# Row-quarter scores, two-pass column maxima and row numbers in PSUM in a four-layer cross-attention kernel

### What is the reference?

```python
# layer 0 (B = 8, 56 queries, 1500 keys, 16 heads of 8)
scores = jnp.einsum('bhqd,bhkd->bhqk', Q, K)
weights = jax.nn.softmax(scores, axis=-1)
x = jnp.einsum('bhqk,bhkd->bhqd', weights, V)
...
# layer 1
scores = jnp.einsum('bhqd,bhkd->bhqk', q, k) / jnp.sqrt(jnp.float32(D_K))
scores = jnp.where(mask == 0, jnp.float32(NEG), scores)
...
# layer 3 (16 heads of 64, 1500 + 56 keys)
xn = _layernorm(x, ln1_w, ln1_b)
latn = _layernorm(latents, ln2_w, ln2_b)
kv_input = jnp.concatenate([xn, latn], axis=1)
...
weight = jax.nn.softmax(weight.astype(jnp.float32), axis=-1).astype(weight.dtype)
```

### What was edited?

Layers 0 and 1: the scores of a pair of chunks are made as matmuls over 32 of the 128 rows (a row group holds the features of four heads) and 224 columns, two row groups alternating into two banks; the mask of layer 1 is laid out once per row group, in two parts. Layers 0, 1 and 3: the maxima over chunks become two tensor_reduce per unit, one over the first eight chunks into a spare slot of ST, one over the rest and that slot. Layer 3: mean and reciprocal deviation of the context rows are copied to PSUM, and the normalization of a batch becomes two tensor_tensor over all twelve chunks in place of twelve tensor_scalar; the small vectors of the column maxima and of the reciprocal sums lie in PSUM as well.

```diff
-MARKS = {0: 56, 1: 52, 3: 52}
+MARKS = {0: 20, 1: 16, 3: 16}
+FIRST = 8
+SLOTS = CH + 2
+RG = 32
+GW = 4 * NQ
...
+        RMX = TR[0:PAIR, 0, 504:508]
+        RDU = TR[0:PAIR, 0, 508:512]
+        ROWM = TR[0:CK, 1, UNIT:UNIT + CH]
+        ROWR = TR[0:CK, 1, UNIT + CH:UNIT + 2 * CH]
...
-            sp.dma_start(MI[:, :], A["mask_1x1xSxS2_ik1"][0, 0, :, :]).then_inc(S("mask_in"), 16)
+            for g in range(4):
+                for part in range(2):
+                    sp.dma_start(MI[RG * g:RG * (g + 1), part, :],
+                                 A["mask_1x1xSxS2_ik1"][0, 0, (NQ - RG) * part:(NQ - RG) * part + RG, :])\
+                      .then_inc(S("mask_in"), 16)
...
                 def score(ring, c, par, half):
...
+                    if c % 2:
+                        return
+                    two = [bank(ring), bank(ring)]
+                    for k in range(2):
+                        keys = slice((c + k) * CK, (c + k + 1) * CK)
+                        if layer == 1:
+                            for part in range(2):
+                                for i, o in enumerate(two):
+                                    g = 2 * half + i
+                                    pe.matmul(o[0:CK, k * GW:(k + 1) * GW], MM[RG * g:RG * (g + 1), part, keys],
+                                              I8[RG * g:RG * (g + 1), part, :], start=(part == 0), stop=False)
+                        for i, o in enumerate(two):
+                            g = 2 * half + i
+                            mm = pe.matmul(o[0:CK, k * GW:(k + 1) * GW], KTT[RG * g:RG * (g + 1), par, keys],
+                                           QP[RG * g:RG * (g + 1), par, GW * g:GW * (g + 1)],
+                                           start=(layer != 1), stop=True)
+                            if k:
+                                mm.then_inc(made, 1)
...
                     if layer == 3:
+                        dve.tensor_copy(ROWM, cmv[:, bass.ds(b * CH, CH), 0:1].rearrange("p c a -> p (c a)"))
+                        rows_in = cnt.mark(dve.tensor_copy(ROWR, crs[:, bass.ds(b * CH, CH)]))
                         dve.wait_ge(S("nat_in3"), 16 * (b + 1))
-                        for c in range(CH):
-                            ins = dve.tensor_scalar(
-                                NAT[:, c, :], NAT[:, c, :],
-                                cmv[:, bass.ds(b * CH + c, 1), 0:1].rearrange("p a s -> p (a s)"),
-                                crs[:, bass.ds(b * CH + c, 1)], ALU.subtract, ALU.mult)
-                        ins.then_inc(S("cn_ready"), 1)
+                        dve.wait_ge(chain, rows_in)
+                        dve.wait_ge(chain, cnt.mark(dve.tensor_tensor(
+                            NAT[:, :, :], NAT[:, :, :],
+                            ROWM.rearrange("p (c a) -> p c a", a=1).to_broadcast([CK, CH, D]), ALU.subtract)))
+                        dve.tensor_tensor(
+                            NAT[:, :, :], NAT[:, :, :],
+                            ROWR.rearrange("p (c a) -> p c a", a=1).to_broadcast([CK, CH, D]), ALU.mult)\
+                           .then_inc(S("cn_ready"), 1)
...
                 def chunk_max(cnt, ring, c, vp, last):
...
+                    if c == FIRST - 1:
+                        dve.wait_ge(used, n)
+                        last[0] = cnt.mark(dve.tensor_reduce(
+                            SU[0:CK, vp, chunks, :], SU[0:CK, vp, 0:FIRST, :].rearrange("p c n -> p n c"),
+                            X_AX, ALU.max))
+                    if c == chunks - 1:
+                        dve.wait_ge(used, n)
+                        dve.wait_ge(chain, last[0])
+                        dve.tensor_reduce(
+                            ACC[:, :], SU[0:CK, vp, FIRST:chunks + 1, :].rearrange("p c n -> p n c"),
+                            X_AX, ALU.max).then_inc(S(f"chunk_max{layer}"), 1)
...
-                    diagonal(rmx, f"diag_made{layer}")
+                    diagonal(RMX, f"diag_made{layer}")
...
-                    dve.wait_ge(chain, cnt.mark(dve.reciprocal(rdu[:, :], TR[0:PAIR, 0, 0:4])))
-                    diagonal(rdu, "sums_diag")
+                    dve.wait_ge(chain, cnt.mark(dve.reciprocal(RDU, TR[0:PAIR, 0, 0:4])))
+                    diagonal(RDU, "sums_diag")
```

More of the change, by code:

```diff
@@ L195, in megakernel @@
         QP = sb("QP", [D, 2, NH * NQ])
-        ST = sb("ST", [128, 2, (CH + 1) * UNIT])
+        ST = sb("ST", [128, 2, SLOTS * UNIT])
         SU = ST[:, :, :].rearrange("p u (c n) -> p u c n", n=UNIT)
@@ L204, in megakernel @@
         XN2 = flat[0:NQ, 0:NB * D].rearrange("p (b d) -> p b d", d=D)
[L205 to L209, removed]
+        MI = flat[:, 11 * D:11 * D + 2 * NK].bitcast(I32).rearrange("p (s n) -> p s n", s=2)
+        MM = sb("MM", [128, 2, NK], BF16)
+        I8 = sb("I8", [128, 2, GW], BF16)
+        ACC = sb("ACC", [CK, UNIT])
         DG = sb("DG", [PAIR, 4, PAIR])
@@ L360, in _ @@
             link(pool.memset(VP[:, :, :, :, 0:1], 1.0))
[L361 to L365, removed]
+            link(pool.memset(I8[:, :, :], 0.0))
+            i8 = I8[:, :, :].rearrange("p s (h q) -> p s h q", q=NQ)
+            for g in range(4):
+                first = i8[RG * g:RG * (g + 1), 0, :, 0:RG]
+                rest = i8[RG * g:RG * (g + 1), 1, :, RG:NQ]
+                link(pool.affine_select(out=first, in_=first, compare_op=ALU.not_equal, fill=1.0,
+                                        base=0, pattern=[[0, 4], [-1, RG]], channel_multiplier=1))
+                link(pool.affine_select(out=rest, in_=rest, compare_op=ALU.not_equal, fill=1.0,
+                                        base=NQ - 2 * RG, pattern=[[0, 4], [-1, NQ - RG]],
+                                        channel_multiplier=1))
             for m, w, k in ((hmask, DH, NH), (pmask, HQ, 2), (pm, NQ, 2)):
@@ L605, in score @@
                 def score(ring, c, par, half):
[L606 to L611, removed]
+                    if layer == 3:
+                        pe.matmul(bank(ring)[0:size(c), 0:UNIT], KTT[:, par, c * CK:c * CK + size(c)],
+                                  QP[:, par, half * UNIT:(half + 1) * UNIT],
+                                  start=True, stop=True).then_inc(made, 1)
+                        return
+                    if c % 2:
+                        return
+                    two = [bank(ring), bank(ring)]
[14 more added lines that the diff above has]
+                                mm.then_inc(made, 1)
                 def maxima_turn(u, up):
@@ L617, in maxima_turn @@
                         mm = pe.transpose(TR[0:PAIR, 0, i * CK:(i + 1) * CK],
-                                          ACC[:, up, 0, i * PAIR:(i + 1) * PAIR], ident[0:CK, 0:CK])
+                                          ACC[:, i * PAIR:(i + 1) * PAIR], ident[0:CK, 0:CK])
                     mm.then_inc(S(f"max_turned{layer}"), 1)
@@ L912, in _ @@
             project_q(1)
-            pe.wait_ge(S("mask_made"), 1)
+            pe.wait_ge(S("mask_made"), 2)
             unit_pe(1)
@@ L1098, in copy_out @@
                     o = bank(ring)
-                    act.activation(SU[0:size(c), vp, c, :], o[0:size(c), 0:UNIT], ACT.Copy).then_inc(used, 1)
+                    if layer == 3 and c == CH:
+                        act.wait_ge(S("edge_filled"), 2)
+                    if layer == 3:
+                        act.activation(SU[0:size(c), vp, c, :], o[0:size(c), 0:UNIT], ACT.Copy).then_inc(used, 1)
+                        return
+                    i, c0 = c % 2, c - c % 2
+                    act.activation(SU[0:CK, vp, c0:c0 + 2, i * GW:(i + 1) * GW],
+                                   o[0:CK, 0:UNIT].rearrange("p (k n) -> p k n", k=2), ACT.Copy).then_inc(used, 1)
                 def exps(u, up, p):
@@ L1414, in diagonal @@
                                       .to_broadcast([PAIR, 4, PAIR]),
-                                      values[:, :].rearrange("p (j a) -> p j a", a=1).to_broadcast([PAIR, 4, PAIR]),
+                                      values.rearrange("p (j a) -> p j a", a=1).to_broadcast([PAIR, 4, PAIR]),
                                       ALU.mult).then_inc(S(name), 1)
@@ L1420, in column_max @@
                     dve.wait_ge(chain, cnt.mark(dve.tensor_reduce(
-                        rmx[:, :], TR[0:PAIR, 0, 0:4 * CK].rearrange("p (j k) -> p j k", j=4), X_AX, ALU.max)))
-                    diagonal(rmx, f"diag_made{layer}")
+                        RMX, TR[0:PAIR, 0, 0:4 * CK].rearrange("p (j k) -> p j k", j=4), X_AX, ALU.max)))
+                    diagonal(RMX, f"diag_made{layer}")
                 def shift(u, up, p):
@@ L1509, in slot @@
                         maxima(c)
-                    if not last:
-                        join_max((s + 1) % 2, running)
                     if not first:
@@ L1522, in unit_dve @@
                     chunk_max(cnt, ring, c, 0, running)
-                join_max(0, running)
                 slot(cnt, ring, 0, 0)
@@ L1649, in _ @@
```

(8 more changed lines are left out.)

### What does the profiler show before the change?

One profiled execution on the slowest core, in us unless ns is written; L12 is line 12 of the kernel. 1 busy time (PEld: TensorE's weight loads), 2 busy tenths in 40 slices (PEclk: granted clock), 3 DMA queues, 4 the chain that ended last, 5 costly groups with the idle time before them and its releaser, 6 DMA issues.

```text
span 2458.2 us, 30876 instructions
## 1 busy us (share of the span) xinstructions
PE 1968.0 (80%) x9904; PEld 1202.4 (49%) x9904; DVE 1796.6 (73%) x2890; ACT 1047.3 (43%) x1534; POOL 935.9 (38%) x382
## 2 busy tenths in 40 slices
PE   5888986799997958777878787777686788888887
PEld 3454545455554436555655555555534344344444
DVE  3877771577675369888989889899522888888872
ACT  4666651566664333433333333333324444434441
POOL 2000300000000036665666666666402656566552
PEclk9999995899997976877667776776577999999997
DMA  2101220000000020000000000000000000000000
GB/s 63 51 26 50 80 57 1 13 26 13 25 25 14 0 66 1 26 0 26 0 26 25 1 25 0 26 0 13 0 3 30 19 13 13 12 9 4 12 0 4
DMA packets 13283, 49.12 MB, mean 20 GB/s; under 512 B 2039, under 2 KB 4904, under 8 KB 13058
## 3 DMA queue, kind: packets, MB, share of 16 engines
q1 hardware_dynamic: 9730, 38.64, 4.7%
q0 software_dynamic: 3456, 9.37, 1.3%
HBM read 41.64 MB, written 6.37 MB: 20 GB/s over the span
## 4 chain that ended last, share of the span: by engine, by line
PE 45%; DVE 19%; issue 18%; POOL 9%; ACT 7%; DVEq 1%; DMA 0%; ACTq 0%; POOLq 0%
PE PS L609 13%; POOL ST L457 5%; DVE ST L1428 4%; POOL ST L461 3%; PE PO L818 3%; DVE m L1562 3%; PE PS L799 3%; DVE VV L1566 3%; DVE NAT L1377 2%; PE PS L968 2%; PE TR L624 2%; PE PS L595 2%; PE PS L601 2%; PE PM L956 2%; PE PO L637 2%
## 5 line engine op out<-in xcount | busy, mean ns | idle before, releaser
L609 PE MATMUL PS<-QP,KTT 128*125 128x448 f32 (+1 forms) x1184 | 529.7, 564 | 33.8 <-ACT ST L1099 32.5
L457 POOL TENSOR_SCALAR ST<-ST,limit 128x1500 f32<-128x1500 f32 x64 | 303.2, 4737 | 316.6 <-DVE limit L1603 275.3
L1104 ACT ACTIVATE ST<-ST 125x1792 f32<-125x1792 f32 x144 | 245.3, 1704 | 373.1 <-DVE ST L1428 370.7
L1562 DVE MAX8 m<-VV 128x8 f32<-128x750 f32 x384 | 347.2, 931 | 15.6
L1099 ACT ACTIVATE ST<-PS 125x448 f32<-125x448 f32 (+1 forms) x592 | 297.5, 549 | 127.1 <-PE PS L609 126.3
L818 PE MATMUL PO<-VV,ST 125*128 125x17 f32 x1536 | 276.4, 324 | 83.4 <-ACT ST L1214 83.4
L1400 DVE TENSOR_TENSOR ACC<-ACC,ST 125x448 f32<-125x448 f32 (+1 forms) x400 | 281.7, 743 | 80.0 <-ACT ST L1099 73.2
L1428 DVE TENSOR_TENSOR ST<-ST,TR 125x1792 f32<-125x1792 f32 x144 | 286.1, 2015 | 64.5 <-PE TR L624 64.5
L609 PEld LDWEIGHTS PS<-QP,KTT 128*125 128x125 f32 (+1 forms) x1184 | 218.1, 192 | 211.4 <-issue 151.4
L818 PEld LDWEIGHTS PO<-VV,ST 125*128 125x128 f32 x1536 | 273.5, 271 | 97.7 <-ACT ST L1214 97.7
L799 PE MATMUL PS<-KTT,QB 128*128 128x500 f32 x384 | 264.5, 846 | 18.1 <-ACT KTT L1180 12.8
(11 more groups left out here) (304 smaller groups left out, 2534.0 us busy)
## 6 DMA issues: line engine op xcount, KB each, us to landing
NAT<-in_ctx SPq DMA_DIRECT2D x24, 750.0 KB
CT<-ctx_transposed SPq DMA_DIRECT2D x16, 750.0 KB, 4.4
ctx_transposed<-CT SPq DMA_DIRECT2D x8, 750.0 KB, 3.4
big<-in_L_ffn_W POOLq DMA_DIRECT2D x2, 2048.0 KB, 12.5
big<-in_L_ffn_We POOLq DMA_DIRECT2D x2, 1024.0 KB, 7.4
ST<-in_L_xattn_Wkv POOLq DMA_DIRECT2D x1, 1024.0 KB, 5.8
wo<-in_L_xattn_Wo POOLq DMA_DIRECT2D x1, 512.0 KB, 12.7
ST<-in_L_xattn_Wq POOLq DMA_DIRECT2D x1, 512.0 KB, 4.0
```

Of the source, the lines that this page charges most:

```text
L457: pool.tensor_scalar(P[:, j % 2, :], SC[:, j % 2, :], limit[:, j % 2:j % 2 + 1], None, ALU.is_ge).then_inc(S("reached"), 1)
L609: pe.matmul(o, KTT[:, par, c * CK:c * CK + size(c)], QP[:, par, half * UNIT:(half + 1) * UNIT], start=(layer != 1), stop=True).then_inc(ma ...
L1104: ins = act.activation(w, w, ACT.Exp, scale=SCALES[layer])
L1562: return mark(dve.max(into[:, 8 * r:8 * r + 8], of))
```

### How long did it take before?

| what | value |
|---|---|
| profiled execution, its own time | 2459.91 us |
| its span in the trace | 2458.2 us |
| TensorE, VectorE, ScalarE, GpSimd busy, share of the span | 80%, 73%, 43%, 38% |
| layer 0, from one transpose of the maxima to the next (turns at 152.45, 172.03 and 193.72 us) | 19.6 and 21.7 us |
| layer 1, the same (521.64, 542.59, 562.35 us) | 21.0 and 19.8 us |
| layer 3, from one column-maximum reduce to the next (2072.15, 2104.36 us) | 32.2 us |
| layer 3, GpSimd busy between 2050 and 2100 us | 35.43 of 50 us |
| layers 0 and 1, GpSimd busy between 150 and 200, and 500 and 550 us | 2.14 and 1.70 of 50 us |

### Faster or slower?

The kernel now needs 6.5% more time.

The changed kernel takes 2618.3 us (median of 4 runs, 2617.74 to 2619.11) against 2457.2 us: 1.0652 times as long, 95% interval 1.0634 to 1.0671. It is slower by 161 us, and the forecast was 84 us faster.

The account below looks back on a forecast made before the run. Layer 3 was taken to decide, with VectorE closing the circle until it drops below TensorE's some 26 us per unit. Sum: 2457.6 - 78 + 5 - 16 + 4, about 2373 us, range 2340 to 2415.

Parts of the forecast that it names:

- the price of the reduces: Two-pass maxima on VectorE: reduces over 8 and 6 slots of 448 priced undisturbed at 3.9 and 2.9 us.
- half pace for a strided read: Reduces with 448-column stride: circles grow 2.5 us in layers 0 and 1, layer 3 gains 20, near 2500 us; slower 0.06.
- the scores cost half: Layers 0 and 1, TensorE: two row groups were expected to overlap, so the scores cost half.
- Only 1.5 us of slack: Layers 0 and 1: VectorE's join ends at 170.5 us, the turn comes at 172.0; a 2.4 us last pass replaces 1.3.
- plus 5 us for layer 0: Layer 0, where a batch's row statistics stand between the passes: expected to lengthen the kernel by 5 us.
- minus 16 for layer 1: Layer 1, which TensorE fills: about 1 us gained per unit, 16 us in all.
- 27.3 us a unit and 78 us saved: Layer 3: VectorE's circle drops below TensorE's work; unit from 32.2 to 27.3 us, 16 x 4.9 = 78 us saved.
- the 26 us: Layer 3, TensorE's own work per unit: 26 matmuls of about 0.78 us plus 5 us of transposes, spreads and projection.
- VectorE's instructions with one SBUF operand are not held up by GpSimd: Layer 3: one-SBUF-operand work keeps its pace beside a busy GpSimd, as the search does at 931 ns for 750 columns.
- The mask load: Start of the kernel: the fourfold mask load and its second conversion cost about 4 us.

### Why was the prediction wrong?

**The main cause.** The change is 161 us slower because layers 0 and 1 grew from 20.2 and 20.1 to 26.5 and 26.7 us a unit, 192 us together, which the 53 us gained in layer 3 could not pay for. The largest part is the price of the two-pass maxima: with only the order of their reads altered (neighbouring values in place of values 1792 bytes apart, which then no longer gives the column maxima) the kernel took 2512.0 in place of 2618.3 us, 42 us less in layer 0, 9 in layer 1 and 43 in layer 3. In layer 0 these passes decide: with full-row scores they alone gave 26.9 us a unit, while the row quarters alone, with the maxima taken as before, gave 22.6. In layer 1 either part alone gives most of the loss: the passes 25.5 us, the quarters 25.9 us at a granted clock of 0.67 (1.00 before).

**The step that failed first: the price of the reduces.** The prediction priced a pass at about 1.08 ns an element, from instructions that read along a row, so 3.9, 2.4 and 2.9 us. They took 6.4, 4.0 and 4.8. The cause is shown: with neighbouring values the same reduces took 3.89 and 2.49 us, with values 8 bytes apart 3.89, with values 16 bytes apart 6.56. The prediction named half pace for a strided read as the strongest way to the other side and gave slower 0.06; it should have been the likely case until a row showed otherwise, since every row that it priced from read neighbouring floats. Even this rival was priced too low in layers 0 and 1, at 2.5 us a unit, about what the last pass alone would add (in layer 3 it left 20 us of the gain, where 53 were measured). With the passes alone the second started right behind the first, so that both lay in the circle, 10.4 us together, and the units of layers 0 and 1 grew by 6.7 and 5.3 us.

**The step that failed with it: "the scores cost half".** The overlap was there: four matmuls of a 32-row quarter took 1.02 us at the full clock, where the same four over 128 rows took 1.7, so they cost 0.6 of that and not half. What was left out is the clock. It fell to its lower level in nearly every unit after a wait of TensorE (2.3 to 3.1 us in layer 1), and then stayed there through ten microseconds and more of unbroken work, most of it on 32 rows, until a 128-row projection; the four matmuls then took 1.86 us, and all else in TensorE was slowed with them (the weighing from 0.96 to 1.70 us). That the 32 rows keep it down, and not waiting or the number of matmuls, is shown twice: the same matmuls over all 128 rows brought layer 0 back to a clock of 0.98 and 20.7 us a unit, with waits of 2.2 us after which the clock mostly stayed up; and with the overlap mostly removed TensorE was busy 94% of layer 1 at a clock of 0.65. Waits have a part in the fall: with full rows and the longer waits of the two passes alone the clock fell as well, but was back within 7 us each time, the end of layer 0 apart (0.88 and 0.92 over the layers). Where between 32 and 128 rows the clock would hold wasn't tried.

**The step on slack in layers 0 and 1.** "Only 1.5 us of slack" before the turn was read rightly, but what two passes do to it was made too small: plus 5 us for layer 0 and minus 16 for layer 1. With full-row scores and passes of 3.9 and 2.95 us, units were 2.3 and 1.2 us longer than before. One tensor_tensor per chunk follows the copies and leaves only 1.3 us behind the last one; a pass over six slots leaves 3. That fits the longer units, though it was not tested by itself: in a circle that is nearly closed, the length of the last piece counts, not VectorE's total.

**Layer 3: the mechanism was right, the size needed both parts.** It was forecast at 27.3 us a unit and 78 us saved; it came out at 28.8 and 53, and at 26.3 with the reads in pairs, where TensorE is busy 98% of the time, near the 26 us that the prediction had added up for it. That VectorE's instructions with one SBUF operand are not held up by GpSimd held: 3.88 us for the pass beside a GpSimd that is busy for 64% of the time. What the prediction did not see is that the parts do nothing alone: row numbers in PSUM alone left the unit at 32.2 us (the maxima waited longer instead, 1530 in place of 974 ns), two passes alone at 32.8. That a kernel with layers 0 and 1 as before and paired reads in layer 3 took 2371.4 us, beside a forecast of 2373, is chance: the forecast took 78 us off layer 3 and 11 off the other two, this kernel 91 off layer 3 and nothing off the others.

**The start.** The mask load was charged 4 us. With it, but with the maxima taken as before, the first column-maximum reduce came 0.2 us later; the start of the changed kernel is 5.6 us later because the first unit's two passes have nothing to hide behind (7.0 us later with the passes and the old mask load, 1.1 with reads of neighbouring values).

**What stays open.** The loss in layers 0 and 1 can't be split into one share for each part, because the parts overlap: 26.9 and 22.6 us alone, 26.5 together in layer 0, and 25.5 and 25.9 alone, 26.7 together in layer 1. In layer 1 the 32-row masks cost time at the full clock as well when the scores use 128 rows (25.3 us a unit at a clock of 0.97); changing between row groups and full rows at every chunk fits that, but was not measured by itself. Nor is it known how much 128-row work brings the clock back: two extra 128-row matmuls ahead of each chunk's quarters left it at 0.71 and 0.65.

### What carries over to other kernels?

Price a reduce by the step between the values that it folds: if a layout puts two of them into neighbouring floats, it runs at full pace (here 3.88 in place of 6.4 us, and 43 us of the kernel). Packing matmuls into row groups is worth what it saves only if the granted clock holds; read it per stretch next to the busy share, because a TensorE that is "100% busy" may be so at half pace. And where two engines lock each other out, look at every instruction that can be held up: here, when only some were changed, the wait moved to the others.

### What did the hardware show that was not expected?

- A reduce over SBUF costs 1.08 ns per float at steps of 4 and 8 bytes and 1.8 to 1.9 at 16, 32 and 1792 bytes.
- TensorE's granted clock stayed at 0.50 while the engine was busy for 5.00 of 5.00 us, mostly with 32-row matmuls; with the same count of 128-row matmuls layer 0 ran at 0.98.
- Mixing 32-row and 128-row matmuls chunk by chunk cost about 0.17 us for two scores at a clock of 0.97.
- ScalarE's copy from PSUM with a step of two floats on the SBUF side took 582 in place of 543 ns, and TensorE took its moving operand at that step with little harm: the two records of a weighing matmul took 559 to 563 ns each in place of 543 to 547, and a unit 26.25 us, against 25.92 where only the reduces read neighbouring floats.
